# Tile placement in SBUF, a reordered statistics step, and the issue order of the expert weights

## The diff under test

The big tiles that TensorE streams or that transfers fill (the weights, their high and low parts, the second norm's output and its parts, the activations, the attention's inputs and parts, the probabilities, x) are declared first, so that they start at multiples of 64 bytes. Before, tiles of 4 and of 8 to 32 bytes per partition stood ahead of them. The statistics of the first sequence in the second norm are aggregated (L489) right after they are taken, ahead of the wait for the second sequence's x2. In `turn_o` a wait on `s_ex` is asked only for the first piece of each sequence. The weights of all nine experts are issued in a row, without the wait on `s_pv`, and `small` (the biases and the router's matrix) goes behind expert 1 and not behind expert 4. GpSimd's order of work is as before.

```diff
--- before.py
+++ after.py
@@ -61,6 +61,16 @@
             return psum[:, 512 * i + first:512 * i + first + size]
 
 
+        w_raw = sb("w_raw", [P, E1, 2 * F], f32)
+        w_high, w_low = sb("w_high", [P, E1, F], f32r), sb("w_low", [P, E1, F], f32r)
+        f = sb("f", [P, TOK], f32)
+        f_high, f_low = sb("f_high", [P, TOK], f32r), sb("f_low", [P, TOK], f32r)
+        act = sb("act", [P, ACT_SLOTS, TOK], f32)
+        ctxT, wkq, wv = sb("ctxT", [P, TOK], f32), sb("wkq", [P, 2 * D], f32), sb("wv", [P, D], f32)
+        wo = sb("wo", [P, D], f32)
+        q_parts, k_parts = sb("q_parts", [P, GROUPS, TOK], f32r), sb("k_parts", [P, GROUPS, TOK], f32r)
+        probT = sb("probT", [P, UNITS, GROUPS * P], f32)
+        x = sb("x", [P, NB, D], f32)
         identf, identb = sb("identf", [P, P], f32), sb("identb", [P, P], bf16)
         ident_strip = sb("ident_strip", [P, P // STRIPS], f32)
         spread = sb("spread", [P, 4, P], f32r)
@@ -71,39 +81,29 @@
         small = sb("small", [P, small_in.shape[1]], f32)
         bu, gate_w = small[:, 0:CH], small[:, CH:CH + E]
         bd_rows, weighed = sb("bd_rows", [P, E1, D], f32), sb("weighed", [P, NB, E1, D], f32)
-        ctxT, wkq, wv = sb("ctxT", [P, TOK], f32), sb("wkq", [P, 2 * D], f32), sb("wv", [P, D], f32)
         wk, wq = wkq[:, 0:D], wkq[:, D:]
-        wo = sb("wo", [P, D], f32)
-        w_raw = sb("w_raw", [P, E1, 2 * F], f32)
-        w_high, w_low = sb("w_high", [P, E1, F], f32r), sb("w_low", [P, E1, F], f32r)
         tanh_gates = sb("tanh_gates", [P, 2], f32)
         minus_half, e_const = sb("minus_half", [P, NB], f32), sb("e_const", [P, E], f32)
 
         idle = sb("idle", [P, P], bf16)
 
 
-        x = sb("x", [P, NB, D], f32)
         stats, mean_var = sb("stats", [P, 2 * NB, 6], f32), sb("mean_var", [P, 2 * NB, 2], f32)
         var_eps, inv_std = sb("var_eps", [P, 2 * NB], f32), sb("inv_std", [P, 2 * NB], f32)
         xn, xnT = sb("xn", [P, NB, D], f32), sb("xnT", [P, TOK], f32)
         q_high, k_high = sb("q_high", [P, TOK], f32r), sb("k_high", [P, TOK], f32r)
         q_low, k_low = sb("q_low", [P, TOK], f32r), sb("k_low", [P, TOK], f32r)
-        q_parts, k_parts = sb("q_parts", [P, GROUPS, TOK], f32r), sb("k_parts", [P, GROUPS, TOK], f32r)
         values = sb("values", [P, NB, HEADS, VC], f32)
         max_rows, max_ones = sb("max_rows", [P, GROUPS], f32), sb("max_ones", [P, GROUPS, P], f32r)
         low_rows = sb("low_rows", [P, 1], f32)
         neg_max = sb("neg_max", [P, NB, GROUPS + P], f32)
         maxT_high, maxT = sb("maxT_high", [P, NB, P], f32r), sb("maxT", [P, NB, P], f32r)
-        probT = sb("probT", [P, UNITS, GROUPS * P], f32)
         inv_sum = sb("inv_sum", [P, UNITS, QB], f32)
         oT = sb("oT", [P, NB, P], f32)
 
 
         wo_gated, x2 = sb("wo_gated", [P, D], f32), sb("x2", [P, NB, D], f32)
         xn2, centred = sb("xn2", [P, NB, D], f32), sb("centred", [P, D], f32)
-        f = sb("f", [P, TOK], f32)
-        f_high, f_low = sb("f_high", [P, TOK], f32r), sb("f_low", [P, TOK], f32r)
-        act = sb("act", [P, ACT_SLOTS, TOK], f32)
         gelu_probe = sb("gelu_probe", [P, 1], f32)
         neg_z, exp_neg_z = sb("neg_z", [P, NB, E], f32), sb("exp_neg_z", [P, NB, E], f32)
         sig_den, sig = sb("sig_den", [P, NB, E], f32), sb("sig", [P, NB, E], f32)
@@ -207,13 +207,10 @@
 
             fetch_w(0)
             sp.dma_start(wo[:, :], wo_in).then_inc(s_wo, 16)
-            for i in range(1, SPLIT_FIRST):
+            for i in range(1, E1):
                 fetch_w(i)
-            sp.dma_start(small[:, :], small_in).then_inc(s_small, 16)
-
-            sp.wait_ge(s_pv, UNITS)
-            for i in range(SPLIT_FIRST, E1):
-                fetch_w(i)
+                if i == 1:
+                    sp.dma_start(small[:, :], small_in).then_inc(s_small, 16)
 
             sp.dma_start(bd_rows[:, :, :], bd_in.partition_broadcast(P)).then_inc(s_bd, 16)
             for b in range(NB):
@@ -459,7 +456,8 @@
 
                 b, first, count = PIECES[n][0] // STRIPS, PIECES[n][0], len(PIECES[n])
                 own = turned_psum[b][:, P * (first % STRIPS):P * (first % STRIPS + count)]
-                dve.wait_ge(s_ex, UNITS - 2 if b else 1)
+                if first % STRIPS == 0:
+                    dve.wait_ge(s_ex, UNITS - 2 if b else 1)
                 dve.wait_ge(s_pv, first + count)
                 v.transpose(own, psum[:, PV_FIRST[first]:PV_FIRST[first] + P * count]).then_inc(s_ot, 1)
 
@@ -484,7 +482,6 @@
                 for b in range(NB):
                     dve.wait_ge(s_o, b + 1)
                     v.bn_stats(stats[:, NB + b, :], x2_psum[b]).then_inc(s_st, 1)
-                for b in range(NB):
                     dve.wait_ge(s_st, NB + b + 1)
                     v.bn_aggr(mean_var[:, NB + b, :], stats[:, NB + b, :]).then_inc(s_mv, 1)
                 dve.wait_ge(s_mv, 2 * NB)
```

## The computation

```python
def _L0_ffn_ref(x, gate_w, gate_bias, Wu, bu, Wd, bd, sWu, sbu, sWd, sbd):
    ...
    scores = jax.nn.sigmoid(x_flat @ gate_w.T + gate_bias)
    top_scores, top_idx = jax.lax.top_k(scores, K)
    top_scores = top_scores / (top_scores.sum(-1, keepdims=True) + 1e-06)
    w = jnp.zeros((T, E), x.dtype).at[jnp.arange(T)[:, None], top_idx].add(top_scores)
    h1 = jnp.einsum('th,efh->etf', x_flat, Wu) + bu[:, None, :]
    a1 = jax.nn.gelu(h1, approximate=False)
    y = jnp.einsum('etf,ehf->eth', a1, Wd) + bd[:, None, :]
    combined = jnp.einsum('te,eth->th', w, y)
    sh = jax.nn.gelu(x_flat @ sWu.T + sbu, approximate=False)
    shared = (sh @ sWd.T + sbd) * 0.1
    return (combined + shared).reshape(b, s, h)
x = x + jnp.tanh(g_xattn[0]) * _L0_xattn_ref(_layernorm(x, axis=-1), ctx_1024, ctx_1024, mask_SxS2_bk0, L0_xattn_Wq, L0_xattn_Wk, L0_xattn_Wv, L0_xattn_Wo)
x = x + jnp.tanh(g_ffn[0]) * _L0_ffn_ref(_layernorm(x, axis=-1), ...)
```

## The kernel as it stood

| what | before |
|---|---|
| time of the kernel, median of 3 | 61.32 us |
| time of the profiled execution | 61.36 us |
| its span (slowest core) | 59.6 us |
| spans of the eight cores | 59.1 to 59.6 us |
| TensorE matmul busy | 53.1 us (89%) |
| VectorE busy | 31.6 us (53%) |
| ScalarE busy | 27.2 us (46%) |
| GpSimd busy | 34.2 us (57%) |
| weights (L206): 9 loads of 512 KB, issue to landing | 7.6 us median |

### Its profile

How to read it: one execution, slowest core, us unless ns; L and a number is a source line. 1 busy time by engine, 2 the same in 40 slices (tenths; PEclk the granted TensorE clock), 3 DMA queues, 4 the chain that set the end, 5 groups by cost and what they waited for, 6 DMA issues and landing times.

```text
span 59.6 us, 1338 instructions; the slowest of 8 cores (59.1 to 59.6 us)
## 1 busy us (share of the span) xinstructions
PE 53.1 (89%) x497; PEld 43.7 (73%) x497; DVE 31.6 (53%) x92; ACT 27.2 (46%) x66; POOL 34.2 (57%) x40
## 2 busy tenths in 40 slices
PE   2999998999999992929999999998999999999930
PEld 0435874558478862319999999978999999999920
DVE  1996366799950877642203999997403112060620
ACT  0822268501367990045990817354090826355000
POOL 3964500419999950310599999979999981000000
PEclk9999999999999999999999999999999999999999
DMA  0661179999980008996997500000000000000011
GB/s 0 171 149 25 14 198 371 146 245 294 308 251 3 0 11 212 258 258 206 290 267 173 119 25 11 5 0 0 0 0 0 0 0 0 11 0 0 0 44 44
DMA packets 2902, 6.12 MB, mean 103 GB/s; under 512 B 576, under 2 KB 1600, under 8 KB 2896
## 3 DMA queue, kind: packets, MB, share of 16 engines
q1 hardware_dynamic: 2576, 5.86, 37.7%
q10 hardware_dynamic: 288, 0.15, 0.9%
q0 software_dynamic: 32, 0.04, 0.5%
HBM read 5.91 MB, written 0.13 MB: 101 GB/s over the span
## 4 chain that ended last, share of the span: by engine, by line
PE 60%; DVE 21%; POOL 7%; issue 4%; ACT 4%
PE psum L841 18%; PE psum L653 8%; POOL exp_neg_z L244 5%; PE psum L705 4%; PE psum L711 3%; PE psum L829 3%; PE psum L830 3%; PE psum L831 3%; PE psum L730 3%; PE psum L723 3%; DVE beats L566 2%; DVE beats L576 2%; DVE psum L464 2%; ACT probT L332 2%; DVE gated_top L600 2%
## 5 line engine op out<-in xcount | busy, mean ns | idle before, releaser
L374 ACT ACTIVATE act<-psum,small 128x256 f32<-128x256 f32 x36 | 14.1, 475 | 12.6 <-PE psum L831 12.2
L841 PE MATMUL psum<-w_raw,act 128*128 128x128 f32 x144 | 17.5, 276 | 0.4 <-DVE moe L621 0.4
L841 PEld LDWEIGHTS psum<-w_raw,act 128*128 128x128 f32 x144 | 16.8, 192 | 0.6 <-DVE moe L621 0.6
L252 POOL TENSOR_TENSOR w_low<-w_raw,w_high 128x512 fp32r<-128x512 f32 x9 | 11.5, 1286 | 0.0
L621 DVE SCALAR_TENSOR_TENSOR moe<-psum,weight,moe 128x128 f32<-128x128 f32 x16 | 4.9, 346 | 12.0 <-PE psum L841 12.0
L829 PE MATMUL psum<-f_high,w_high 128*128 128x256 f32 x32 | 9.7, 303 | 0.0
L831 PE MATMUL psum<-f_low,w_high 128*128 128x256 f32 x32 | 9.0, 282 | 0.0
L830 PE MATMUL psum<-f_high,w_low 128*128 128x256 f32 x32 | 9.0, 282 | 0.0
L248 POOL CAST w_high<-w_raw 128x512 fp32r<-128x512 f32 x9 | 5.6, 625 | 5.3 <-DMA w_raw<-wffn_in 5.3
L653 PE MATMUL psum<-idle 128*128 128x512 bf16 x17 | 6.3, 543 | 1.1 <-DVE idle L396 1.1
L830 PEld LDWEIGHTS psum<-f_high,w_low 128*128 128x128 f32 x32 | 6.1, 191 | 0.0
(11 more groups left out here) (121 smaller groups left out, 77.0 us busy)
## 6 DMA issues: line engine op xcount, KB each, us to landing
w_raw<-wffn_in SPq DMA_DIRECT2D x9, 512.0 KB, 7.6
bd_rows<-bd_in SPq DMA_DIRECT2D x1, 576.0 KB, 12.2
x<-x_in SPq DMA_DIRECT2D x1, 128.0 KB, 3.0
ctxT<-ctxT_in ACTq DMA_DIRECT2D x1, 128.0 KB, 2.8
wkq<-wkq_in SPq DMA_DIRECT2D x1, 128.0 KB, 2.7
out<-moe SPq DMA_DIRECT2D x2, 64.0 KB, 1.6
wv<-wv_in SPq DMA_DIRECT2D x1, 64.0 KB, 4.2
wo<-wo_in SPq DMA_DIRECT2D x1, 64.0 KB, 4.7
```

What stands on the lines that cost most here:

```text
L252: g.tensor_tensor(w_low[:, i, :], w_raw[:, i, 0:F], w_high[:, i, :].bitcast(f32), ALU.subtract).then_inc(s_wl, 1)
L374: a.activation(act[:, n % ACT_SLOTS, :], up_psum(n), ACT.Gelu, bias=bu[:, n:n + 1]).then_inc(s_ge, 1)
L841: last = mm(y_psum(i, b), act[:, (FC * i + c) % ACT_SLOTS, seq(b)], w_raw[:, i, F + P * c:F + P * (c + 1)], start=(c == 0), stop=(c == FC ...
```

## Timing with the edit

Change in run time: -1.1%.

The changed kernel takes 60.81 us (median of 4 runs, 60.67 to 60.92), beside 61.32 us (61.17 to 61.73) for the kernel before in the same comparison. The ratio is 0.989, with a 95% interval of 0.985 to 0.993: 0.4 to 0.9 us faster. The profiled execution took 60.92 us at a span of 59.2 us (slowest core; 58.7 to 59.2 us over the eight), where it was 61.36 and 59.6 us before. Comparisons leave out runs in which part of the chip ran at a lower clock; where such a run was the profiled one, its clock is given.

The account below looks back on a forecast made before the run. TensorE was taken to set the pace from the first up product to the last down product. From 61.32 us, 0.1 us for the aggregation and 0.1 us for the placement came off: 61.1 us, range 60.1 to 61.6 us.

Parts of the forecast that it names:

- The dropped wait: VectorE's transposes of the attention products: dropping a wait was estimated to save a few hundredths of a us.
- The aggregation: VectorE, second norm: one of two steps, 0.23 us together, moves into the wait for the second x2; minus about 0.1 us.
- The placement: TensorE's up matmuls, 0.013 us slower each than down: aligned tiles could give nothing, 0.7 or 1.4 us; 0.1 us counted.
- Issuing all loads in a row brings nothing: Expert weight loads: giving up the hold gains nothing directly; transfers end sooner, which nobody waits for.
- The way to a slower time: Nine loads share bandwidth, weights 1 to 4 land over 3 us later, GpSimd's splits pass 24.8 us: about 62.2 us; slower 0.18.

## Looking back

### Why the prediction came out as it did

Main cause: the kernel is faster because one semaphore instruction fewer stands ahead of two of VectorE's four transposes of the attention products, and most of the gain is a pause of VectorE's sequencer (the part that reads its instructions) that no longer lies on the chain. With the second wait alone dropped there, the stretch from the first transpose to var_eps (the second norm's variance plus a constant), which lies on the chain that sets the end, fell from 5.12 to 4.64 us, as in the changed kernel (4.63 us), and the time by a ratio of 0.993; with only the waits put back into the changed kernel, the ratio to before was 1.001. The whole change has 0.989, and 0.49 us of 61.32 us make 0.992; the rest is within the intervals.

- **Total and direction** (61.1 us forecast, 60.81 us measured, range 60.1 to 61.6): right, but by luck. The two terms of 0.1 us that made up the sum both measured nothing, and a term put at a few hundredths measured 0.49 us.
- **The dropped wait, "a few hundredths"**: mis-sized by ten times or more, and this is the step that failed. It brought 0.49 us. The two instructions themselves cost about 0.09 us (0.07 us of it in the first pair), for with all waits kept and the pause out of view the stretch was 4.73 us. The other 0.39 us are the pause. In the kernel before, the semaphore instruction for the fourth transpose ran at 21.54 us, when the last attention product was done, and the transpose started only at 22.02 us. VectorE's timeline before the change had 0.31 to 0.33 us of idle time ahead of this transpose on all eight cores, put down to "issue", and the prediction did not use it.
- **What the pause is tied to**: a place in the instruction stream fits every run. With every wait kept and one redundant, long satisfied wait added ahead, the fourth transpose followed its semaphore instruction by 0.06 us instead of 0.48, and the stretch fell to 4.73 us. With the wait dropped from the second transpose alone it was 4.71 us. With the weight loads issued in a row and nothing else changed, one core's wait for the last product ended 2.71 us after the first transpose instead of 2.07 us, and the pause behind it was 0.46 us all the same, so it was not spent during the wait. With the two waits swapped, the semaphore instruction of the fourth transpose ran 1.68 us after the first one, the transpose again 0.48 us behind it, and the pause was almost hidden (4.73 us).
- **A separate wait and the sequencer**: the Trainium skill, "Perfetto Trace Analysis", section "Per-engine timelines", says that a sequencer-only instruction waits in the sequencer, which reads the next instruction afterwards, while a VectorE instruction waits in a queue of its own and leaves the sequencer free. The first half agrees with the traces: the pause began only once the separate late wait was over, at 21.54 us in the kernel before. The second half agrees in part: with the two waits swapped, the separate instruction ahead of the second transpose asked for a value reached long before, and it still ran only at 19.46 us, just after the first transpose had started (19.45 us; 0.01 us apart on all eight cores). So it did not run ahead of a transpose that was still waiting.
- **What causes the pause** is open. The Trainium skill, "Runtime: NRT & Kernel Launch", section "Instruction fetch mechanics", says that instructions are streamed in blocks of 16 KiB and that crossing into the next is mostly hidden. The pause is not a wait for such a transfer in flight: on the 16 cores of the two kernels with the loads in a row and all waits in place, no instruction packet moved between 0.6 and 4.5 us after the first transpose, and the pause (from 2.1 to 2.6 us after the first transpose on twelve of them) was there on each. Whether it is a crossing into instructions already loaded no run here shows.
- **The aggregation, 0.1 us**: wrong, it brought nothing. From the second bn_stats to var_eps it is 0.55 us with and without the reordering. Two short operations listed as 0.23 us in the chain had overlapped with what was ahead of them.
- **The placement, 0.1 us counted**: wrong, nothing. Alone it gave a ratio of 0.999 (0.995 to 1.004), and up and down matmuls kept their pace (0.12 us and 1.70 us for sixteen). The argument in the prediction against it, that the down matmuls stream such a tile at the better pace, was the right one to follow to the end.
- **Issuing all loads in a row brings nothing**: right in the time; alone it gave a ratio of 1.0021 (0.9977 to 1.0065). It was not without effect, as the stretch was 0.08 to 0.63 us longer on five of the eight cores. In the changed kernel no core shows this.
- **The way to a slower time** (nine loads share the bandwidth, GpSimd's splits run late and the inverse deviation waits behind them): it did not come about, and its mechanism is shown only in part. The loads did take longer from issue to landing, 9.6 to 11.1 us instead of 6.4 to 8.2 us. But the split of expert 4 ended only some 0.6 us later by the median of the eight cores (21.9 and 22.6 us). The latest end, 24.16 us with 0.27 us to spare, has its like in the kernel with the loads as before and only the wait dropped: 24.19 us with 0.39 us to spare. No core waited.

### What to carry to other kernels

Look at idle time that the profile puts down to "issue" on an engine that lies on the chain; here 0.32 us of it, nearly the same on eight cores, was worth more than all that the change was built around. Where an instruction needs two waits, drop what another wait already implies: that saved 0.07 us in the first pair whatever the pause did. The order of two waits decides which one is separate (here the one written second), but swapping them did not shorten the first pair (0.90 us both ways); it helped the fourth transpose only because the pause then began earlier. A change that adds or removes an instruction can shift such a pause on or off the chain, so an ablation is to be compared by the stretch it touches, and a neutral instruction added is a fair control. And a difference between the slowest cores of two kernels can be one between cores: look at all eight before it is put down to the change.

### What was not expected of the hardware

- VectorE's sequencer paused for 0.46 us at one place of its instruction stream, whether the wait ahead of it ended 2.07 us after the first transpose (kernel before, 21.54 us) or 2.71 us after it (loads in a row, 21.86 us), and one instruction more or less ahead removed it from view.
- TensorE's last attention product is late on 9 of the 72 traced cores: it starts 1.84 to 2.39 us after the first transpose instead of 1.72 to 1.80 us, with up to 0.36 us of idle time among the products that the profile puts down to "issue". On exactly these nine a 16 KB instruction packet of queue q8 landed 0.05 to 0.60 us after the first transpose; on the other 63 it had landed 0.08 us or more before it. Five of the nine are in the kernel with the loads in a row alone, three in the changed kernel with the waits put back, and one in the kernel with a redundant wait added, whose loads are as before. That TensorE waits there for its own instructions fits, but no run was made for it.
